# Block attention of a graph network: where the probabilities are transposed, how the value product is tiled, and where the masks are kept

**Profile.** How to read it: one execution, slowest core, us unless ns; L and a number is a source line. 1 busy time by engine, 2 the same in 40 slices (tenths; PEclk the granted TensorE clock), 3 DMA queues, 4 the chain that set the end, 5 groups by cost and what they waited for, 6 DMA issues and landing times.

```text
span 3066.0 us, 34319 instructions
## 1 busy us (share of the span) xinstructions
PE 2856.8 (93%) x13533; PEld 1811.3 (59%) x13533; DVE 1539.9 (50%) x2874; ACT 1057.7 (34%) x1426; POOL 114.7 (4%) x96
## 2 busy tenths in 40 slices
PE   8989999988786799999999999999999999999999
PEld 5778444477665345666544666644666644666644
DVE  8773868468886354333434333444334444333354
ACT  2233544257776312323311333311333311333221
POOL 0000000010000001000001000011000010100010
PEclk9989999989998999999999999999999999999999
DMA  5244111010204003001000000001000101000101
GB/s 167 66 140 107 69 55 67 30 35 18 61 21 124 14 27 100 1 1 41 1 29 25 1 1 28 15 15 39 1 1 5 38 15 35 4 1 1 42 1 67
DMA packets 50063, 115.28 MB, mean 38 GB/s; under 512 B 18017, under 2 KB 18272, under 8 KB 47484
## 3 DMA queue, kind: packets, MB, share of 16 engines
q1 hardware_dynamic: 49097, 112.07, 12.0%
q10 hardware_dynamic: 816, 1.12, 0.1%
HBM read 89.22 MB, written 23.95 MB: 37 GB/s over the span
## 4 chain that ended last, share of the span: by engine, by line
PE 90%; DVE 5%; ACT 3%; issue 1%; DMA 0%; DVEq 0%; ACTq 0%
PE psA L1703 12%; PE psA L1657 8%; PE psC L1339 6%; PE psD L1339 6%; PE psC L1642 5%; PE psD L1642 5%; PE psB L1332 4%; PE psB L1478 3%; PE psB L1431 3%; PE psA L1431 3%; DVE PT L906 3%; PE psC L1729 3%; PE psA L1621 3%; PE psC L1750 2%; PE psD L1750 2%; PE psC L1431 2%
## 5 line engine op out<-in xcount | busy, mean ns | idle before, releaser
L1703 PE MATMUL psA<-QK 128*125 128x512 f32 (+1 forms) x960 | 369.5, 519 | 65.3 <-DVE cols L906 58.7
L906 DVE CUSTOM_DVE_ANT_0 PT<-psA,M 125x1250 f32<-125x1250 f32 x160 | 233.6, 1460 | 325.6 <-PE psA L1703 325.6
L587 ACT ACTIVATE PT<-psB 125x1250 f32<-125x1250 f32 x160 | 195.0, 1219 | 537.3 <-PE psB L1332 505.9
L1703 PEld LDWEIGHTS psA<-QK 128*125 128x125 f32 x960 | 172.7, 187 | 254.0 <-issue 163.6
L577 ACT ACTIVATE PT<-PT,cols 125x1250 f32<-125x1250 f32 x170 | 225.6, 1327 | 208.2 <-DVE cols L906 207.3
L1657 PE MATMUL psA<-XT,WS 128*128 128x512 f32 (+1 forms) x672 | 245.6, 521 | 7.2 <-DVE PT L1167 6.2
L1332 PE MATMUL psB<-ident_sb,PT 125*125 125x125 f32 x1700 | 216.2, 274 | 13.6 <-DVE PT L917 7.6
L1332 PEld LDWEIGHTS psB<-ident_sb,PT 125*125 125x125 f32 x1700 | 212.4, 190 | 20.2 <-issue 12.7
L1657 PEld LDWEIGHTS psA<-XT,WS 128*128 128x128 f32 x672 | 128.3, 192 | 123.5 <-issue 115.3
L1339 PE MATMUL psC<-PT,VH 125*128 125x375 f32 (+1 forms) x640 | 179.4, 426 | 0.0
L1339 PE MATMUL psD<-PT,VH 125*128 125x375 f32 (+1 forms) x640 | 179.2, 426 | 0.0
(11 more groups left out here) (293 smaller groups left out, 4379.1 us busy)
## 6 DMA issues: line engine op xcount, KB each, us to landing
PT<-in_spline_w SPq DMA_DIRECT2D x18, 1024.0 KB, 4.8
WS<-in_m_w SPq DMA_DIRECT2D x8, 1024.0 KB, 5.3
count_t_dram<-PT SPq DMA_DIRECT2D x10, 546.9 KB
count_dram<-PT SPq DMA_DIRECT2D x10, 546.9 KB
mask_dram<-M SPq DMA_DIRECT2D x10, 546.9 KB
M<-count_t_dram SPq DMA_DIRECT2D x10, 546.9 KB
M<-count_dram SPq DMA_DIRECT2D x10, 546.9 KB
M<-mask_dram SPq DMA_DIRECT2D x10, 546.9 KB
```

The costliest lines, as they stand in the source:

```text
L587: act.activation(pt[0:TP, k % 2, :, c:c + TP], blocks_B[0:TP, :, 0:TP], ACT.Copy).then_inc(placed, 1)
L906: dve.tensor_tensor_reduce(slot(i), source, M[0:TP, i % T, :], -1.0, NO_ROW, ALU.add, ALU.min, own(shift2, i)).then_inc(shifted, 1)
L1703: mm = pe.matmul(psA[0:TP, c0:c0 + w0], QK[:, 0, TP * t:TP * (t + 1)], QK[:, 1, c0:c0 + w0], start=True, stop=True)
```

**Timings so far.**

- median of 3 runs: 3062.49 us (3062.42 to 3067.16)
- the profiled execution's own time: 3067.89 us
- its span: 3066.0 us
- mean granted TensorE clock, share of full speed: 0.982
- TensorE matmul busy: 2856.8 us (93%), x13533
- TensorE weight load busy: 1811.3 us (59%), x13533
- VectorE busy: 1539.9 us (50%)
- ScalarE busy: 1057.7 us (34%)
- DMA: 115.28 MB, mean 38 GB/s
- chain that ended last: PE 90%, DVE 5%, ACT 3%, issue 1%

**Computes.**

```python
def _sparse_attention(x, src, dst, wq, bq, wk, bk, wv, bv, wo, bo):
    N, D = x.shape                      # 1250, 512
    H, Dh = (NUM_HEADS, D // NUM_HEADS) # 4, 128
    q = (x @ wq + bq).reshape(N, H, Dh) * Dh ** (-0.5)
    k = (x @ wk + bk).reshape(N, H, Dh)
    v = (x @ wv + bv).reshape(N, H, Dh)
    scores = jnp.einsum('ehd,ehd->eh', q[src], k[dst])
    smax = jax.ops.segment_max(scores, src, num_segments=N)
    ex = jnp.exp(scores - smax[src])
    denom = jax.ops.segment_sum(ex, src, num_segments=N)
    attn = ex / denom[src]
    out = jax.ops.segment_sum(attn[:, :, None] * v[dst], src, num_segments=N)
    return out.reshape(N, D) @ wo + bo
...
for i in range(NUM_BLOCKS):             # 4
    y = _cond_layer_norm(x, cond, s1_w[i], s1_b[i], b1_w[i], b1_b[i])
    y = _sparse_attention(y, src, dst, wq[i], bq[i], wk[i], bk[i], wv[i], bv[i], wo[i], bo[i])
    x = x + y
    y = _cond_layer_norm(x, cond, s2_w[i], s2_b[i], b2_w[i], b2_b[i])
    y = jax.nn.relu(y @ m_w1[i] + m_b1[i]) @ m_w2[i] + m_b2[i]
    x = x + y
```

**Patch.** P is the matrix of probabilities. It is no longer transposed on TensorE: VectorE transposes it in 32x32 blocks (`turn3`), after which partitions 32a to 32a+31 hold the key nodes of a block for the query rows 32a to 32a+31 of each tile. The division moves to ScalarE (`divide3`). The value product is made of four row strips of 32 partitions each, with a contraction of 32 key nodes, 320 columns (290 for the last strip), and one PSUM bank per strip (`chunk`). For that V is stored to DRAM and loaded back four times, once into each strip (`value_store`, `values_load`). A head's value product runs while the next head's scores are made. The projections of the next head are spread over the tiles in pieces (`piece`). The masks are loaded from DRAM tile by tile into three slots (`mask_load`), 125x1250 for each of the 160 tiles. The lines of the old loops that are left out below stand in the kernel before.

```diff
+NP = 1280
+NK = NP // 32
+STRIP = (32, 32, 32, TP - 96)
...
+        MP = sb("MP", [128, T * N + 2 * T * GW + R * N + 6 * TP])
+        M = MP[:, 0:T * N].rearrange("p (t n) -> p t n", t=T)
+        PT = MP[:, T * N:T * N + 2 * T * GW + R * N]
         SB = PT[:, 2 * T * GW:].rearrange("p (r n) -> p r n", r=R)
...
+        turned_p = MP[:, 0:T * NP]
+        strip_p = [MP[:, T * NP + NP * i:T * NP + NP * (i + 1)] for i in range(2)]
+        qk = [QK, MP[:, 12 * NP:12 * NP + 2 * N].rearrange("p (a n) -> p a n", a=2)]
+        values4 = MP[:, 12 * NP + 2 * N:16 * NP + 2 * N].rearrange("p (k d) -> p k d", d=DH)
+        mask_slot = [OT[:, 2, :], OT[:, 3, :], MP[:, 16 * NP + 2 * N:16 * NP + 3 * N]]
...
+        strip_ps = [psC[:, :], psD[:, :], bank_B[0], bank_B[1]]
+        piece_ps = bank_B[2]
...
+        def turned_at(n, t=None):
+            major, minor = (("c", "t"), ("t", "c"))[n % 2]
+            v = turned_p.rearrange(f"p ({major} {minor} x) -> p t c x", t=T, x=128)
+            return v if t is None else v[:, t]
+        def piece_of(h, t):
+            if t < 3:
+                return "v", t
+            if t < 9 and h + 1 < HEADS:
+                return "qk"[(t - 3) // 3], (t - 3) % 3
+            return None, 0
+        def mask_loaded(i):
+            return 64 + 32 * (i // 3 + 1)
...
+            def mask_load(i):
+                s = m_in[i % 3]
+                sp.wait_ge(s, mask_loaded(i - 3))
+                sp.dma_start(mask_slot[i % 3][0:112, :], mask_dram[i % T][0:112]).then_inc(s, 16)
+                sp.dma_start(mask_slot[i % 3][112:TP, :], mask_dram[i % T][112:TP]).then_inc(s, 16)
+            def value_store(n, p):
+                sp.wait_ge(v_done, 3 * n + p + 1)
+                if n:
+                    sp.wait_ge(values_in, 64 * (3 * n + p - 2))
+                tiles = VALUE_TILES[p]
+                rows = value_dram[128 * tiles[0]:128 * (tiles[-1] + 1), :]
+                sp.dma_start(rows.rearrange("(t p) d -> p t d", p=128), vh[:, tiles[0]:tiles[-1] + 1, :]).then_inc(value_out, 16)
+            def values_load(n, p):
+                sp.wait_ge(value_out, 16 * (3 * n + p + 1))
+                at_least(sp, values_in, 64 * (3 * n + p))
+                if n:
+                    sp.wait_ge(chunk_used, T * (n - 1) + (4, 8, T)[p])
+                k0, k1 = 4 * VALUE_TILES[p][0], 4 * (VALUE_TILES[p][-1] + 1)
+                for a_ in range(4):
+                    sp.dma_start(values4[32 * a_:32 * (a_ + 1), k0:k1, :],
+                                 value_dram[32 * k0:32 * k1, :].rearrange("(k p) d -> p k d", p=32)).then_inc(values_in, 16)
             for t in range(T):
...
                 if t == T - 2:
                     sp.wait_ge(agg_ready, T)
...
+                    for i in range(3):
+                        mask_load(i)
...
             for b in range(BLOCKS):
...
+                for h in range(HEADS):
+                    n = b * HEADS + h
+                    for t in range(T):
+                        if t == 1 and h:
+                            values_load(n - 1, 2)
+                        if 1 <= t <= 3:
+                            value_store(n, t - 1)
+                        if t == 5:
+                            values_load(n, 0)
+                        if t == 9:
+                            values_load(n, 1)
+                        i = T * n + t + 3
+                        if i < T * HEADS * (b + 1):
+                            sp.wait_ge(shifted, G3 + i - 2)
+                            mask_load(i)
...
+                values_load(b * HEADS + HEADS - 1, 2)
...
+            def copy_q(n, c0, w0, bank, count):
+                act.wait_ge(q_ready, 3 * n + (c0 // BANK if count == 1 else 2) + 1)
+                act.activation(qk[n % 2][:, 0, c0:c0 + w0], bank, ACT.Identity, bias=q_bias[:, n:n + 1], scale=QSCALE).then_inc(q_done, count)
+            def exponent3(i):
+                p = strip_p[i % 2][0:TP, 0:N]
+                act.wait_ge(shifted, G3 + i + 1)
+                act.activation(p, p, ACT.Exp, bias=own(shift2, i), scale=-1.0, accum_out=own(den2, i)).then_inc(exped, 1)
+            def divide3(i):
+                p = strip_p[i % 2][0:TP, 0:N]
+                act.wait_ge(inv_step, I3 + i + 1)
+                act.activation(p, p, ACT.Copy, scale=own(inv2, i)).then_inc(prob_ready, 1)
+            def take_strips(n):
+                act.wait_ge(chunk_used, T * (n + 1))
+                for a_ in (2, 3):
+                    w = STRIP[a_]
+                    act.activation(OT[:, n % HEADS, :].rearrange("p (t c) -> p t c", t=T)[:, :, 32 * a_:32 * a_ + w],
+                                   strip_ps[a_][:, 0:T * w].rearrange("p (t c) -> p t c", t=T), ACT.Copy).then_inc(acc_taken, 1)
...
                 for h in range(HEADS):
...
+                    n = b * HEADS + h
                     for t in range(T):
...
+                        exponent3(T * n + t)
+                        divide3(T * n + t)
+                        if t == 0 and h >= 2:
+                            take_strips(n - 2)
+                        what, c = piece_of(h, t)
+                        if what == "q":
+                            copy_q(n + 1, COLS[c][0], COLS[c][1], piece_ps[:, 0:COLS[c][1]], 1)
+                take_strips(b * HEADS + HEADS - 2)
+                take_strips(b * HEADS + HEADS - 1)
...
+            def copy_k(n, c0, w0, bank, count):
+                dve.wait_ge(k_ready, 3 * n + (c0 // BANK if count == 1 else 2) + 1)
+                dve.tensor_scalar(qk[n % 2][:, 1, c0:c0 + w0], bank, bk[:, n:n + 1], None, ALU.add).then_inc(k_done, count)
+            def shift3(i):
+                dve.wait_ge(raw_ready, G3 + i + 1)
+                dve.wait_ge(m_in[i % 3], mask_loaded(i))
+                if i >= 2:
+                    dve.wait_ge(turned, G3 + i - 1)
+                settle(dve)
+                dve.tensor_tensor_reduce(strip_p[i % 2][0:TP, 0:N], psA[0:TP, 0:N], mask_slot[i % 3][0:TP, :], -1.0, NO_ROW,
+                                         ALU.add, ALU.min, own(shift2, i)).then_inc(shifted, 1)
+            def recip3(i):
+                dve.wait_ge(exped, G3 + i + 1)
+                dve.reciprocal(own(inv2, i), own(den2, i)).then_inc(inv_step, 1)
+            def turn3(i):
+                n, t = divmod(i, T)
+                dve.wait_ge(prob_ready, P3 + i + 1)
+                at_least(dve, chunk_used, T * (n - 1) + t + 1 if n else 0)
+                dve.transpose(turned_at(n, t), strip_p[i % 2].rearrange("p (c x) -> p c x", x=128)).then_inc(turned, 1)
+            def take_values(n, p):
+                h, tiles = n % HEADS, VALUE_TILES[p]
+                dve.wait_ge(v_ready, 3 * n + p + 1)
+                dve.wait_ge(bv_in, 16 * (n // HEADS + 1))
+                if n:
+                    dve.wait_ge(value_out, 16 * (3 * n + p - 2))
+                full = len(tiles) - (p == 2)
+                bias = bv_all[:, DH * h:DH * (h + 1)]
+                ins = dve.tensor_tensor(vh[:, tiles[0]:tiles[0] + full, :], piece_ps[:, 0:DH * full].rearrange("p (t d) -> p t d", d=DH),
+                                        bias.unsqueeze(1).to_broadcast([128, full, DH]), ALU.add)
+                if p == 2:
+                    left = N - 128 * (T - 1)
+                    ins = dve.tensor_tensor(vh[0:left, T - 1, :], piece_ps[0:left, DH:2 * DH], bias[0:left], ALU.add)
+                ins.then_inc(v_done, 1)
+            def take_strips(n):
+                dve.wait_ge(chunk_used, T * (n + 1))
+                for a_ in (0, 1):
+                    w = STRIP[a_]
+                    dve.tensor_copy(OT[:, n % HEADS, :].rearrange("p (t c) -> p t c", t=T)[:, :, 32 * a_:32 * a_ + w],
+                                    strip_ps[a_][:, 0:T * w].rearrange("p (t c) -> p t c", t=T)).then_inc(acc_taken, 1)
...
                 for h in range(HEADS):
...
+                    n = b * HEADS + h
                     for t in range(T):
...
+                        i = T * n + t
+                        shift3(i)
+                        if t or h:
+                            turn3(i - 1)
+                        recip3(i)
+                        if t == 0 and h >= 2:
+                            take_strips(n - 2)
+                        what, c = piece_of(h, t)
+                        if what == "v":
+                            take_values(n, c)
+                        if what == "k":
+                            copy_k(n + 1, COLS[c][0], COLS[c][1], piece_ps[:, 0:COLS[c][1]], 1)
+                n = b * HEADS + HEADS - 1
+                take_strips(n - 1)
+                turn3(T * n + T - 1)
+                take_strips(n)
...
-            def turn_p(g, i):
-                pe.wait_ge(prob_ready, (g and g - G3 + P3) + (i + 1))
-                at_least(pe, placed, g + i)
+            def turn_p(i):
+                pe.wait_ge(prob_ready, i + 1)
+                at_least(pe, placed, i)
                 for j in range(T):
```

(150 more changed lines are left out.)

89 lines of the change are left out of this document (12 added, 77 removed).

**Outcome.** The edit saved 5.3% of the run time.

The kernel takes 2902.55 us (median, 2899.74 to 2904.57) against 3064.82 us for the kernel before in the same job: a ratio of 0.9469, 95% interval [0.9452, 0.9485], or 162 us less. The profiled execution's span is 2897.6 us against 3066.0 us, at a mean granted TensorE clock of 0.980 (before 0.982).

A forecast was written before the change was run, and what follows sets the result against it. TensorE was taken to bound the attention blocks: 275 us per block against 319, so four blocks give -176 us, 2887 us, plus 8 us for the unseen: 2895 us predicted, range 2850 to 3010, faster 0.83.

The forecast's parts named there:

- What leaves TensorE leaves the end: Attention blocks: TensorE is busy in nearly every slice and 90% of the chain, so time taken from it shortens the kernel.
- the removal: Attention heads: the change takes the transposes off TensorE, 12.5 us per head.
- the filled waits: Between scores: TensorE fills the time in which it waits for VectorE; no separate size given.
- The price of the transposes: Attention heads: ten transposes of 1.25 us each leave TensorE, 12.5 us per head.
- Four strips at once: Value product: all four strips overlap, so 32 keys cost 0.54 us, a head 21.7 us and a block 87 us.
- with two strips at a time: Value product, strongest counter-case: 1.07 us per 32 keys, 43 us per head, kernel about 3230 us; slower overall given 0.14.
- The change between full and strip shape: Value product chunks: switching shape adds an estimated 0.2 us per chunk, 8 us per block.
- The waits at the end of a block: Each attention block: about 10 us of waits, as the last tile's softmax and the last eviction are bare.
- The sum: Attention block: scores 85, V 35, q and k 50, value product 87, shape 8, waits 10: 275 us against 319.
- the 8 us allowed for the unseen: Whole kernel: 8 us added to the 2887 us sum for effects not seen.
- The work moved to the other engines and the DMA fits: Attention tiles: VectorE's and ScalarE's new work and the streamed masks should fit beside 6 to 7 us per tile.

**Why the prediction was right, and where its terms were off.**

The main cause: TensorE no longer transposes the probabilities, and in the new order of the work it has no idle time to take that work up. With ten transposes per tile put back into the changed kernel it took 3070.98 us instead of 2902.55, 168 us more, which is 1.0017 [1.0007, 1.0027] times the kernel before; the measured gain is 162 us. Attention is limited by TensorE: in a middle head it is busy for 69.69 of 69.69 us, so what leaves it leaves the end.

Point by point:

- **What leaves TensorE leaves the end.** Right for the changed kernel, and only partly for the old order. With nine of ten transposes simply left out, the kernel before took 2957.59 us, 110 us less, because in several tiles of a head the transposes ran while TensorE would have waited for VectorE (1.63 us of a period of 4.11 us once they were gone). The forecast named both effects, the removal and the filled waits; TensorE's waits for VectorE ahead of the scores went from 58.7 to 10.9 us.
- **The price of the transposes.** Mis-sized: 1.25 us for the ten of a tile is the listed time of the group, while the scores behind it start 1.09 us after its start, so 43.6 us leave a block and not 50. The forecast added up what stays on TensorE and not what leaves it, so this did not move its time.
- **Four strips at once.** The forecast took from two overlapping 17-row products that four 32-row products would overlap too, at 0.54 us for 32 keys. Measured 0.54 us, and all four start within 0.02 us. Replaced by products of full height and nearly the same columns (1250 for 1280), the kernel was only 48 us faster, so the overlap is complete; with two strips at a time the forecast's own estimate was a loss of some 340 us.
- **The change between full and strip shape.** Mis-sized: put at 0.2 us for each of the 40 chunks of a block, 8 us, from the gaps around those two products. Measured 0.40 us (a period of 8.09 us against 7.64, less 0.05 us for the columns), but for about 31 changes only, since the last head's ten chunks stand in a row: 12.4 us, 4 us more than forecast. The 0.40 us are 0.10 ahead of the strips, 0.19 in them and 0.11 in the full product behind them. The Trainium skill's page "TensorEngine Tiling (Array Packing)", section "Tiling Modes", says that changing the mode drains TensorE while changing the tile does not; the trace fits this, with a loss on either side of a group of strips and none between strips.
- **The waits at the end of a block.** Forecast about 10 us, measured 5.9 to 7.3 us of idle TensorE per block. Not forecast: in three of the four blocks the granted clock fell to half behind the 1.67 us wait for the last transposed tile. The ten chunks behind that wait took 23.5 us there and 21.8 us in the other block, so it costs 1.7 us each time.
- **The sum.** 275 us per block forecast, 276.4 to 279.5 measured, 278.2 on average; the 8 us allowed for the unseen took up more than half of the difference, 4 x 3.2 = 13 us. 2895 us forecast, 2902.55 measured.
- **The work moved to the other engines and the DMA fits.** Right. VectorE's transpose takes 1.51 us and ScalarE's division 1.34 us (VectorE's took 0.88), beside 6 to 8 us per tile. With the mask loads cut to two rows the kernel took 2894.88 us, so streaming the masks costs 7.7 us by the medians and 4.1 us by the profiled spans. The fourfold copy of V was not taken away by itself; TensorE's weight loads waited 2.3 us for it in the whole span.

Where the 41.0 us of a block come from: 43.6 us of transposes are gone, TensorE's idle time fell by 10.3 us (16.7 to 6.4), and the strip form takes back about 14 us; that makes 40. With the transposes put back the idle time was 4.9 us, 11.8 less than before, against the same 14 us, which is why that kernel is level with the kernel before. The three sizes come from separate runs and views, so that they add up like this is a reading, not a measurement.

That strips overlap hangs on the order of the products. With the same products, but the four key blocks of a strip one after another, a chunk took 5.7 us instead of 2.35 and the kernel 3642.85 us. The Trainium skill's page "TensorE: Matmul & The Clock Gate", section "The mechanism", says that matmuls are not reordered, neither in their starts nor in their ends. The trace agrees only in part: the second strip starts at 1906.19 us, ahead of the last three instructions of the first strip (1906.45 to 1906.99 us), which stand before it in the program; but it stays idle for the 1.19 us before that, although it is free.

**What to carry to other kernels.**

Work moved off the bounding engine is worth its issue spacing (1.09 us for ten transposes, not the listed 1.25), and only in the stretches where that engine does not wait anyway; leave the work out once in the old order to see which those are. Row strips with one PSUM bank each let four 32-row products run in the time of one, if neighbouring products lie in different strips and groups are long enough to pay 0.40 us for each excursion. A DMA in the chain that ended last is not a price: read the wait of the engine that needed it, and how often it occurs.

**What the runs showed of the hardware that was not expected.**

TensorE's granted clock fell to half within a block, where the kernel before kept 1.00. Ahead of the last head's value product TensorE waits 1.67 us. The first product behind the wait, and four neighbouring stretches of the changed kernel (columns as above):

```profile
1877.82 0.53 PE L1758 MATMUL psC<-MP 32*128 32x320 f32 x1 [1.67 <-DVE MP L1274]
...
1876.00:1878.00 2.00, 0.33 (x6) 0.18 (x8) 1.76 (x2) 0.85 (x3) 0.00 (x0) 1.00 0.69 180
1878.00:1880.00 2.00, 2.00 (x24) 1.82 (x28) 0.00 (x0) 0.00 (x0) 0.00 (x0) 0.66 0.48 82
1880.00:1882.00 2.00, 2.00 (x20) 1.92 (x17) 0.00 (x0) 0.00 (x0) 0.00 (x0) 0.50 0.00 0
1882.00:1884.00 2.00, 2.00 (x36) 1.65 (x32) 0.00 (x0) 0.00 (x0) 0.00 (x0) 0.99 0.00 0
```

So for about 3 us the clock was at its lower level (0.50 of full speed is 1.2 GHz), with TensorE busy throughout. This happened in three of the four blocks; in the other one the clock stayed at 1.00 behind the same wait, and so it did in the kernel before behind a wait of 1.74 us in every head.

Neither the wait nor the strip shape is needed for it. With strips one after another the clock fell in a middle head in which TensorE was listed as busy for all of the 111.5 us (first line), and stayed at 0.50 for at least 80 us at the end of a block. With products of full height in place of the strips it fell in two of the four blocks, here behind a wait of 1.47 us (second line):

```profile
1300.00:1310.00 10.00, 10.00 (x24) 6.50 (x24) 1.56 (x2) 1.79 (x2) 0.00 (x0) 0.52 0.13 39
...
1854.00:1856.00 2.00, 2.00 (x6) 1.20 (x4) 0.00 (x0) 0.00 (x0) 0.00 (x0) 0.55 0.34 71
```

What brings it down stays open.

VectorE's transpose of 128x1280 fp32 in 32x32 blocks took 1.505 to 1.514 us in all 160 cases, in both of its output layouts.
